# Products of the first T matrix on GpSimd in three of eight steps

### Which function is being tuned?

```python
def _tp(x0, x1, y0, y1, w000, w011, w101, w110):
    out0 = (einsum('eu,ev,uvw->ew', x0, y0, w000) + INV_SQRT3 * einsum('euk,evk,uvw->ew', x1, y1, w110)) / sqrt(fan0)
    out1 = (einsum('eu,evk,uvw->ewk', x0, y1, w011) + einsum('euk,ev,uvw->ewk', x1, y0, w101)) / sqrt(fan1)
...
m0, m1 = _tp(xj0, xj1, e0, e1, wm000, wm011, wm101, wm110)
...
agg = segment_sum(msgs, row, num_segments=N)
u0, u1 = _tp(x0, x1, a0, a1, wu000, wu011, wu101, wu110)
...
x = _layernorm(x + node_features + _merge(u0 + ud0, u1 + ud1))
```

### What does the change do?

In steps 1, 3 and 5 of each tile ScalarE copies the first T matrix (`high[:, 0]`) to a new SBUF tile TS, and GpSimd multiplies TS by RX[1:4] into the first half of ZZ. VectorE multiplies the second T matrix alone in these steps. TensorE waits for the copy before it refills `high`, and for GpSimd's products before the sums. In GpSimd's program the three products stand ahead of add_components 0, 1 and 2.

```diff
+SHARED = (1, 3, 5)
+NSH = len(SHARED)
...
+        TS = sb("TS", [128, T])
...
+        def shared_after(t, s):
+            return t * NSH + (SHARED.index(s) + 1)
...
         @block.gpsimd
+            def share(t, s, par):
+                pool.wait_ge(t_evac, shared_after(t, s))
+                if not (isinstance(t, int) and t == 0 and s < 2):
+                    pool.wait_ge(z_used, t * S + (s - 1))
+                pool.tensor_tensor(ZZ[:, s % 2, 0:3, :], TS[:, :].rearrange("p (k e) -> p k e", k=1)
+                                   .to_broadcast((128, 3, T)), RX[:, par, 1:4, :], ALU.mult).then_inc(z_pool, 1)
...
+                share(t, 1, par)
                 add_components(t, 0, fresh)
                 if front:
                     features(f, pos)
+                share(t, 3, par)
                 add_components(t, 1, fresh)
...
                 if back:
                     scatter(b, 1, pos)
+                share(t, 5, par)
                 add_components(t, 2, fresh)
...
         @block.scalar
+            def t_out(t, s):
+                act.wait_ge(filled, op_after(t, s, 3))
+                if not (isinstance(t, int) and t == 0 and s == SHARED[0]):
+                    act.wait_ge(z_pool, shared_after(t, s) - 1)
+                act.activation(TS[:, :], high[:, 0, 0:T], copy).then_inc(t_evac, 1)
...
+                        if point == 0 and s in SHARED:
+                            t_out(t, s)
...
         @block.vector
+                    if s in SHARED:
+                        dve.tensor_tensor(ZZ[:, h, 3:6, :], high[:, 1:2, 0:T].to_broadcast((128, 3, T)),
+                                          RX[:, par, 4:7, :], ALU.mult).then_inc(made, 1)
+                    else:
+                        ...
...
         @block.tensor
             def fill_a(t, s, half, par, fresh):
                 free_of(t, s, half, fresh)
+                if half and s - 1 in SHARED:
+                    pe.wait_ge(t_evac, shared_after(t, s - 1))
...
             def sums(t, s):
                 pe.wait_ge(made, op_after(t, s, 3))
+                if s in SHARED:
+                    pe.wait_ge(z_pool, shared_after(t, s))
```

More of the change, by code:

```diff
@@ L197, in build @@
         q_half, q_made = sem("q_half"), sem("q_made")
+        t_evac, z_pool = sem("t_evac"), sem("z_pool")
         a_used, z_used, q_used = sem("a_used"), sem("z_used"), sem("q_used")
@@ L377, in mark_prior, with body @@
                                    ALU.mult).then_inc(prior_made, 1)
-            def body(t, back, front):
+            def share(t, s, par):
[4 more added lines that the diff above has]
+                                   .to_broadcast((128, 3, T)), RX[:, par, 1:4, :], ALU.mult).then_inc(z_pool, 1)
+            def body(t, par, back, front):
                 pos = body_pos(t, back, front)
@@ L420, in _ @@
             pool.wait_ge(consts_in, NCONST)
-            body(0, False, True)
+            body(0, 0, False, True)
             with pool.Fori(0, (TILES - 3) // 2) as i:
[L423 to L426, removed]
+                body(2 * i + 1, 1, True, True)
+                body(2 * i + 2, 0, True, True)
+            body(TILES - 2, 1, True, True)
+            body(TILES - 1, 0, True, False)
             mark_prior(TILES - 1)
@@ L642, in body @@
                     dve.wait_ge(filled, op_after(t, s, 3))
[L643 to L647, removed]
+                    if s in SHARED:
+                        dve.tensor_tensor(ZZ[:, h, 3:6, :], high[:, 1:2, 0:T].to_broadcast((128, 3, T)),
+                                          RX[:, par, 4:7, :], ALU.mult).then_inc(made, 1)
+                    else:
+                        dve.tensor_tensor(ZZ[:, h, :, :].rearrange("p (n k) e -> p n k e", n=2),
+                                          high[:, 0:2, 0:T].rearrange("p n (k e) -> p n k e", k=1)
+                                          .to_broadcast((128, 2, 3, T)),
+                                          RX[:, par, 1:7, :].rearrange("p (n k) e -> p n k e", n=2), ALU.mult
+                                          ).then_inc(made, 1)
                     if back and s < 3:
```

### What does the profiler show before the change?

How to read it: one execution, slowest core, us unless ns; L and a number is a source line. 1 busy time by engine, 2 the same in 40 slices (tenths; PEclk the granted TensorE clock), 3 DMA queues, 4 the chain that set the end, 5 groups by cost and what they waited for, 6 DMA issues and landing times.

```text
span 3711.5 us, 53008 instructions
## 1 busy us (share of the span) xinstructions
PE 3425.3 (92%) x17640; PEld 1148.0 (31%) x17689; DVE 3271.6 (88%) x3237; ACT 958.2 (26%) x1875; POOL 2000.3 (54%) x1329
## 2 busy tenths in 40 slices
PE   5999999999999999999999999999999999997664
PEld 1222222223232222222232222322222222323564
DVE  3898899899898998988998998989889889896998
ACT  2222222222222222222222222222222222220666
POOL 4565656656556556656565565566565565643000
PEclk9999999999999999999999999999999999998777
DMA  4701101101101001011011011010010110102998
GB/s 166 255 17 18 20 16 19 19 16 21 19 13 23 17 16 22 16 19 19 16 19 19 16 22 18 14 22 17 17 20 16 19 19 16 20 14 72 329 345 301
DMA packets 110234, 193.28 MB, mean 52 GB/s; under 512 B 14848, under 2 KB 78080, under 8 KB 110080
## 3 DMA queue, kind: packets, MB, share of 16 engines
q1 hardware_dynamic: 56112, 112.62, 9.0%
q0 software_dynamic: 47040, 48.21, 8.2%
q10 hardware_dynamic: 7056, 32.12, 2.1%
HBM read 112.60 MB, written 80.28 MB: 52 GB/s over the span
## 4 chain that ended last, share of the span: by engine, by line
PE 70%; DVE 20%; issue 8%; DMA 1%; ACT 1%; DVEq 0%; SPq 0%; POOL 0%; ACTq 0%; POOLq 0%
PE banks L757 17%; PE banks L772 16%; PE banks L749 9%; DVE arena L643 5%; PE banks L735 5%; PE banks L812 4%; PE banks L764 4%; PE banks L805 4%; DVE arena L635 3%; DVE arena L630 3%; PE banks L744 3%; DVE arena L680 2%; DVE arena L625 2%; PE banks L820 2%; PE banks L800 2%
## 5 line engine op out<-in xcount | busy, mean ns | idle before, releaser
L643 DVE TENSOR_TENSOR arena<-banks,RX 128x3072 f32<-128x3072 f32 x392 | 1313.1, 3350 | 9.6 <-PE banks L750 6.2
L366 POOL TENSOR_TENSOR arena<-arena 128x1024 f32<-128x1024 f32 x196 | 464.5, 2370 | 832.7 <-DVE arena L635 832.7
L757 PE MATMUL banks<-arena,W 128*64 128x512 f32 x3136 | 866.2, 631 | 0.0
L772 PE MATMUL banks<-arena,sum 128*32 128x512 f32 x4704 | 754.6, 600 | 0.1
L630 DVE TENSOR_TENSOR arena<-banks,RX 128x1024 f32<-128x1024 f32 x392 | 478.2, 1220 | 271.9 <-PE banks L735 269.0
L635 DVE TENSOR_TENSOR arena<-banks,RX 128x1536 f32<-128x1536 f32 x392 | 687.5, 1754 | 27.7
L625 DVE TENSOR_TENSOR arena<-banks,RX 128x1024 f32<-128x1024 f32 x392 | 476.5, 1216 | 56.8 <-ACT RX L478 52.8
L749 PE MATMUL banks<-RX,WT 64*128 64x512 f32 x784 | 456.9, 664 | 60.4 <-DVE arena L630 60.4
L368 POOL TENSOR_TENSOR arena<-arena 128x1024 f32<-128x1024 f32 x196 | 463.9, 2367 | 15.4
L750 PE MATMUL banks<-XT,WT 64*128 64x512 f32 x784 | 457.0, 664 | 0.0
L478 ACT ACTIVATE RX<-banks 128x512 f32<-128x512 f32 x343 | 205.2, 598 | 924.5 <-PE banks L812 500.9
(11 more groups left out here) (77 smaller groups left out, 3123.7 us busy)
## 6 DMA issues: line engine op xcount, KB each, us to landing
acc<-zeros SPq DMA_DIRECT2D x49, 640.0 KB, 9.3
arena<-acc SPq DMA_DIRECT2D x49, 640.0 KB, 5.6
out_dram<-arena ACTq DMA_DIRECT2D x49, 640.0 KB, 5.9
arena<-xT_dram SPq DMA_DIRECT2D x49, 512.0 KB, 6.0
rows<-srcT_dram SPq DMA_DIRECT2D x49, 256.0 KB, 3.2
arena<-xQ_dram SPq DMA_DIRECT2D x49, 128.0 KB, 6.1
G<-x_dram,icur POOLq DMA_INDIRECT x196
XI<-x_dram,icur POOLq DMA_INDIRECT x196, 2.6
```

The costliest lines, as they stand in the source:

```text
L366: pool.tensor_tensor(q, PB[:, g:g + 2, 0, :], PB[:, g:g + 2, 1, :], ALU.add).then_inc(q_half, 1)
L643: dve.tensor_tensor(ZZ[:, h, :, :].rearrange("p (n k) e -> p n k e", n=2), high[:, 0:2, 0:T].rearrange("p n (k e) -> p n k e", k=1) .to_br ...
L757: last = pe.matmul(acc0[64 * q:64 * q + 64, 0:T], W000[:, 4 * s + i, :], PA[:, s % 2, i, :], start=(s == 0 and half == 0), stop=False)
L772: last = pe.matmul(acc1[32 * k:32 * k + 32, 0:T], sum4[:, 28 - 4 * s:60 - 4 * s], ZZ[:, s % 2, 3 * n + k, :], start=(s == 0 and n == 0), s ...
```

### How fast was the old version?

| | |
|---|---|
| time, median of 3 runs | 3713.46 us (3710.8 to 3713.49) |
| profiled execution, its own time | 3713.43 us |
| its span | 3711.5 us |
| busy over the span: PE, DVE, ACT, POOL | 3425.3 (92%), 3271.6 (88%), 958.2 (26%), 2000.3 (54%) us |
| busy in the 500 us from 1500 to 2000: PE, DVE, ACT, POOL | 483.8, 451.6, 115.4, 297.3 us |
| chain of work that ended last: PE, DVE, issue | 70%, 20%, 8% |
| granted TensorE clock, mean | 0.963 |

### What was predicted before the run?

The prediction took TensorE to set the time in the tile loop. Its terms were 3713 - 0 (removed) + 0 (added) = 3713 us, with a range of 3702 to 3732 us.

### What happened to the run time?

The kernel needs nearly the same time, 0.49% more.

| | before | after |
|---|---|---|
| time, median of 15 runs | 3712.98 us (3710.18 to 3715.0) | 3730.96 us (3719.51 to 3741.05) |
| ratio | | 1.0049, 95% interval 1.0039 to 1.0059 |
| profiled execution, its own time / span | 3713.43 / 3711.5 us | 3738.08 / 3735.5 us |
| busy PE, DVE, ACT, POOL | 3425.3, 3271.6, 958.2, 2000.3 us | 3420.7, 3127.4, 1045.8, 2503.6 us |
| chain that ended last: PE, DVE, issue | 70%, 20%, 8% | 75%, 19%, 4% |

The account below looks back on a forecast made before the run.

Parts of the forecast that it names:

- 0 us added: Whole tile: ScalarE copy (about 0.6 us) and GpSimd product (3.55 us), three times a tile, were claimed to add 0 us.
- 2.3 us of margin: Step 5, the tightest: GpSimd's product was to end near 1539.2 us, ahead of TensorE's sums at 1541.50.
- The strongest way to a slower kernel: GpSimd's product takes 4.9 us, holding TensorE's sums 1 us a tile: about 3762 us; slower by over 0.2%: chance 0.20.
- 0 us removed: Steps 1, 3, 5: VectorE saves an estimated 5 us a tile, claimed off TensorE's path, so 0 us gained.
- the ceiling of what a faster VectorE can give: TensorE's four waits for VectorE a tile, 2.2 us: at most 110 us over 49 tiles, to about 3603 us.
- The range: Whole kernel: predicted time between 3702 and 3732 us.
- the forecast of no change: Whole kernel: 3713 us, as before; chance 0.65 of staying within 0.2%.

### Why was the prediction wrong?

**The main cause.** The change made the kernel 18 us slower (3730.96 against 3712.98 us), because GpSimd, with three more products of 3.64 us in a tile, comes so late to the turn of the tile that its last short op there (the second subtraction that splits the node features, 1.41 us) still runs when VectorE starts a cast of four numbers a partition. The cast then stands until GpSimd's op ends: 736 ns in the median in place of 159. It lies on the path between step 0 and step 1, and TensorE's wait there grew from 54.1 to 82.9 us over the span, from 1.07 to 1.69 us a tile. Moving the cast and the comparison of row numbers that follows it away from there, to a place where VectorE waits for TensorE, turned the change's loss of 18 us into a gain of 13 us; leaving out the third product alone brought the kernel back to 3713.66 us.

**The term that failed: 0 us added.** The prediction followed GpSimd's queue to TensorE's sums, found 2.3 us of margin there, and stopped. That margin held (3.2 us in the trace after; TensorE waits for no product). It did not follow the queue to the end of the tile, nor ask which VectorE ops could stand because GpSimd runs. The trace before showed it: an index op of VectorE on four numbers a partition (the TENSOR_SCALAR into todump) took 618 to 1243 ns, and in all 38 tiles from 400 to 3000 us it ended with a GpSimd op. I had read one tile, where it took 0.80 us, and took the length for its own. The strongest way to a slower kernel was named as late products that hold TensorE's sums; a late GpSimd was right, whom it holds was wrong. In place of 0 us the meeting cost 0.62 us of TensorE's wait a tile, 28.8 us over the span.

**The rule beside it.** In the Trainium skill, the page SBUF — State Buffer, section Who interferes with whom, says that VectorE and GpSimd share a port pair as an exclusive lock, and that casts and tensor_scalar may take it while tensor_reduce never does on this chip. The traces agree: after the change the cast and the TENSOR_SCALAR end with GpSimd's op, and the TENSOR_REDUCE that runs beside GpSimd in all 38 tiles takes 668 to 676 ns. The products from PSUM, 1.22 us before and after, show no such thing either. The ports themselves no run shows.

**0 us removed: nearly right, for one step not.** VectorE's half alone, without copy and GpSimd product, ran in 3710.37 us against 3713.77, so 5 us a tile of saved VectorE time gave 3 us in all or nothing. That TensorE sets the time, and that the saving of steps 3 and 5 falls where VectorE waits for TensorE anyway, held. But the prediction had TensorE run without a gap from the product of step 1 to step 7, and step 2 is on the path: with VectorE's half alone TensorE's refills of step 2 start 0.15 and 0.22 us earlier in a tile, which were gaps too short for the list of waits. In a tile in which TensorE's clock stays whole VectorE needs 5.0 us from the product of step 1 to step 2 in the kernel before (3.85 with the change and the two ops moved), and two index ops lie in it, one of them held by GpSimd for 1.22 to 1.24 us. The tile that I read was one of the quick ones, at half clock, where that op took 0.80 us. With the cast and comparison moved away, the change in step 1 alone brought these 0.21 us a tile, 11 us in all (3641.66 to 3630.53). With VectorE's half alone they show only in the tiles at whole clock, 67.39 us in place of 67.60. The tiles that fall to half clock for a stretch (last section) take 69.00 us with and without it, and were 24 of 46 in place of 22, so that 2 us were left over the 46 tiles.

The prediction put 2.2 us a tile, four waits, as the ceiling of what a faster VectorE can give. One of the four is no wait: the 0.25 us in step 7 stand where a matmul's record is missing in that trace (340 records a tile; other runs have 341, at the same distances, and no wait).

**The sum as measured,** for the profiled runs, which differ by 24.0 us. The tiles are counted in the two timelines from TensorE's first transpose of XI in a tile to the same in the next, 46 full tiles in each:

| us a tile (tiles) | before | after |
|---|---|---|
| TensorE at whole clock | 67.60 (24) | 68.00 (27) |
| one stretch at half clock | 69.00 (22) | 69.47 (13) |
| two such stretches | none | 70.97 (6) |

At whole clock the change costs 0.40 us a tile, 18 us in 46 tiles; the half clock costs 37 us in place of 31, 6 us more. Together that is 24.5 us. In the median tile at whole clock TensorE's refill in step 1 starts 0.57 us later, and step 2 gets 0.21 us of it back, which is what the shorter product of step 1 saves.

**The range held the time, the forecast of no change did not.** The runs of the changed kernel spread from 3719.51 to 3741.05 us. In its profiled execution GpSimd holds the cast or the comparison in every one of 38 tiles, and what differs most between tiles is the half clock. The six quickest of its 15 runs show a mean granted clock of 0.969 to 0.970 and the six slowest 0.963 to 0.967, so the spread goes with the clock; in the kernel before, though, the same range of the mean goes with a spread of 5 us, and why one run has more of it than another stays open.

### What carries over to other kernels?

Before work is given to GpSimd, list the short VectorE ops on SBUF alone (casts, tensor_scalar) and see in the trace whether they end with GpSimd's ops; a 0.16 us op on the path can stand for as long as the GpSimd op beside it still runs. Follow a fuller queue to the end of the loop body, not only to the first reader of the new result. And look first for short ops that stand between the last product of one round and the first of the next: moving two of them into a wait brought 72 us, while halving 147 VectorE products, 1.6 us less in each, brought 3 us or nothing.

### What did the runs show of the hardware?

**What GpSimd holds.** The cast ended 0.02 to 0.03 us behind the end of the GpSimd op beside it in all 36 meetings of the changed kernel, and in all 37 of the kernel before with one wide GpSimd op more (3.60 us a tile, read by nobody, put ahead of the cast), which took 3847.49 us. A SCALAR_TENSOR_TENSOR on four numbers, 0.15 us alone, ended with GpSimd's op too in all 26 tiles of the changed kernel in which they met. Not every GpSimd op does this: in the changed kernel with the cast and the comparison moved to step 7, the comparison ran beside GpSimd's indirect gathers in all 39 tiles, and its ops took 282 ns in the median and 430 at most. With the cast alone moved, the first of them met GpSimd's subtraction in place of the gathers and took 697 to 1423 ns in 38 tiles.

**TensorE's clock.** Moving the two ops, the cast and the comparison, brought 72 us where 52 us of wait were to be gained. The difference goes with TensorE's clock. In the kernel before the granted clock falls to half, 1.2 in place of 2.4 GHz, behind the waits of step 1, in 22 of 46 tiles; those take 69.00 us, the others 67.60. Timeline of TensorE in the kernel before:

```profile
1219.37 1.08 PE L757 MATMUL banks<-arena,W 128*64 128x512 f32 x4
...
1221.24 0.39 PE L735 MATMUL banks<-ST,sel 32*128 32x512 bf16 x2
1222.71 0.39 PE L744 MATMUL banks<-ST,sel 32*128 32x512 bf16 x3 [1.08 <-DVE arena L625]
...
1223.84 0.93 PE L749 MATMUL banks<-RX,WT 64*128 64x512 f32 x1 [0.41 <-DVE arena L630]
...
1225.57 1.97 PE L757 MATMUL banks<-arena,W 128*64 128x512 f32 x4
```

Windows of the kernel before (us, busy time of PE, PEld, DVE, ACT, POOL, then granted clock, DMA share, GB/s); the first lies in that stretch:

```profile
1225.00:1227.00 2.00, 2.00 (x6) 0.29 (x4) 1.77 (x2) 0.00 (x0) 1.39 (x1) 0.50 0.00 0
...
500.00:3000.00 2500.00, 2414.70 (x12434) 726.86 (x12467) 2252.24 (x1501) 577.92 (x1062) 1494.08 (x990) 0.99 0.11 18
```

Then the same long stretch in the kernel before with the two ops moved, and in the kernel with the wide GpSimd op ahead of the cast:

```profile
500.00:3000.00 2500.00, 2454.11 (x12767) 741.85 (x12767) 2306.05 (x1537) 588.70 (x1086) 1529.03 (x1012) 1.00 0.10 19
```

```profile
500.00:3000.00 2500.00, 2386.38 (x12002) 712.58 (x12002) 2216.90 (x1443) 553.48 (x1019) 1553.22 (x981) 0.96 0.09 17
```

The four matmuls of L757, 1.08 us ahead of these waits, take 1.97 us at half clock. Added up over windows of 2 us from 400 to 3000 us, what is missing to the full clock is 30.7 us before, 35.8 us after the change, 105.8 us with the wide GpSimd op, and 0.0 us in both kernels with the two ops moved. There TensorE still waits 0.53 and 0.61 us in steps 0 and 1, and the clock stays whole; before, it waited 0.53, 1.08 and 0.41 us. With the two ops moved all 46 tiles take 66.73 us: 0.87 us less than at whole clock before (the 1.08 us are gone, the wait behind them is 0.2 us longer), or 40 us over 46 tiles, and another 31 us where the half clock was. So a wait of TensorE in this loop was worth more than its own length: its removal gave back the wait and the clock behind it.
